# Target scores in fp32r with copies made by POOL and ACT, and a changed order of the output transposes and maxima, in a fused cross-attention and mixture-of-experts kernel

## The chip, the cores and the metric

The kernel runs on one core of a Trainium2 chip. The metric is the device time of one execution in microseconds (us), the median of several runs. Engines are named as in the profile: PE is TensorE (PEld its weight loads), DVE is VectorE, ACT is ScalarE, POOL is GpSimd, SP issues DMAs.

## The reference

All in fp32, for 32 sequences of 128 tokens of width 128, with a context of 128 tokens of width 256 each. The mask is the same for queries and keys.

```
xn  = layernorm(x)
k,v = split((ctx @ W_src.T + b_src) * mask)          # 8 heads of 16
q   = (xn @ W_tgt.T + b_tgt) * mask
s   = q k^T / sqrt(16);  s = -inf where mask == 0
u   = softmax(s) @ v
x   = x + tanh(g_xattn) * ([xn, u] @ W_out.T + b_out)
h   = layernorm(x);  p = softmax(h @ router_w.T)     # 8 experts
top two of p, normalised by their sum -> weights c
x   = x + tanh(g_ffn) * sum_e c_e * gelu(h @ w1[e]) @ w2[e]     # 128 -> 512 -> 128
```

## The kernel before

The program is written engine by engine, with semaphores between them. It has two parts that overlap for a short while.

**Attention** goes in steps (g, k): g counts groups of four sequences, k = 0 to 3 the steps in a group, and the steps of an attention group run from (0, 0) to (9, 1) alone, then six more of them mixed with slots. Each stage of a sequence has a lag in steps: in one step the projection works on sequence n (LAG_PROJ 4), the target scores on n - 1 (LAG_SCORE 5), the source scores on n - 2 (LAG_ST 6), the product with the values on n - 3 (LAG_PV 7), the output transposes and the normalisation on n - 4 (LAG_O 8). Groups are transposed, projected and normalised again with lags 3 (LAG_OUT), 4 (LAG_ROUTE) and 5 (LAG_SEND).

The scores are computed twice. The *target* scores (query on partitions, L1426, with a mask term L1430) are reduced by DVE to the maximum of every row and head, L1205: first the *far* half of the four banks, then the *near* half, which waits for ACT's exponent of the near half of the sequence before. PE transposes the maxima (L1444), ACT copies them with a minus sign into `maxT` in fp32r (L691, `copy_maxima`), PE spreads them over the banks with a 0/1 matrix (L1411, fp32r) and adds the *source* scores (key on partitions, L1416); ACT takes the exponent (L710, near and far). So the target scores serve for the maxima alone, and these cancel in the softmax. `score_block` holds L1411, L1416, L1426 and L1430. Both kinds of scores read `qT` (DVE, L1265) and `kblk` (POOL, L587), the keys of a strip of 32 partitions laid out for two heads with zeros in place of the other's.

A step on PE: transpose xn (L1455), project keys and values (L1461, L1464), transpose the output of the heads (L1473, which DVE then normalises, L1233 and L1236), project query and residual (L1478, L1479), in some steps of a group four matmuls more (L1508 output projection, L1517 router logits, L1491 and L1501 transposes), then L1444, the product with the values (L1532), and the scores. An fp32 matmul stands in the trace as two instructions.

POOL makes kblk in each step, the reciprocal roots of both layernorms (L594, L603), the mask term `pen` (L614) and the addition of the output bias to xs (L624), for which DVE's L1270 waits one group later. From g = 5 on it also sends the normalised rows to the experts' regions in DRAM, `rows`, by indirect DMA (L639), two in a step.

**Feed-forward** goes in 71 slots of 128 rows of one expert: SP loads `xg` from `rows`, PE transposes it (L1564), L1573 and L1586 are the two products with gelu between them (ACT L815), DVE scales (L1331), and POOL sends the results to `picked` (L657). DVE makes the plan of the slots in pieces between its other work. Slots 0 to 24 need the rows of the first four groups, the last 30 slots the rows of all of them. At the end the two results of each token are read back and added.

## Time and profile before

| | |
|---|---|
| median of 3 runs | 334.58 us (333.62 to 334.91) |
| the profiled execution | 335.18 us, its span 333.4 us |
| PE busy | 301.5 us (90%) |
| PEld busy | 267.2 us (80%) |
| DVE busy | 213.8 us (64%) |
| ACT busy | 189.2 us (57%) |
| POOL busy | 202.9 us (61%) |
| mean granted clock of PE | 0.974 |
| DMA | 34.61 MB, mean 104 GB/s |

Busy time says how long an engine had work in it, not that it held the others up. Matmuls are pipelined: a row of several of them is read best by the distance of its start to that of the next row. In a timeline, the bracket behind a row is the time in which the engine was idle before it, and what ended that.

### The profile page before, as it was taken

The numbers are of one execution on the slowest core, as the hardware profiler recorded it, in microseconds if no ns is written. First come the engines' busy times: TensorE is split into PE (matmuls) and PEld (weight loads), VectorE is DVE, ScalarE is ACT, GpSimd is POOL, SyncE is SP. The second block draws the span as 40 slices with busy tenths as digits, with TensorE's granted clock in tenths as the row PEclk, the third lists the DMA queues.
The fourth block names the chain that finished last, engine by engine and source line by source line (L and its number), as shares of the span: only waits on it lengthen the run. The fifth ranks groups of instructions, "written<-read, shape, count | busy, mean of one in ns | idle before, by whom it ended". The sixth has DMA issues, their size and how long they took to land.

```text
span 333.4 us, 11014 instructions
## 1 busy us (share of the span) xinstructions
PE 301.5 (90%) x3649; PEld 267.2 (80%) x3649; DVE 213.8 (64%) x909; ACT 189.2 (57%) x470; POOL 202.9 (61%) x269
## 2 busy tenths in 40 slices
PE   8699899999999999997988979999998999999920
PEld 3577787787878878785778969999998999999910
DVE  3647566679888887889567896336852334335653
ACT  3276758778696886867585427547444444444400
POOL 3523334233686868857455878878878875656850
PEclk9999999999999999999799997999999999999985
DMA  6524612202131211850144122311353442139346
GB/s 217 176 90 160 219 39 66 60 24 96 49 111 53 66 50 49 248 145 31 53 100 113 58 68 79 89 50 50 96 124 95 130 114 78 60 124 307 96 131 189
DMA packets 41237, 34.61 MB, mean 104 GB/s; under 512 B 5044, under 2 KB 36950, under 8 KB 41184
## 3 DMA queue, kind: packets, MB, share of 16 engines
q1 hardware_dynamic: 32608, 23.10, 24.1%
q0 software_dynamic: 4320, 8.47, 7.1%
q10 hardware_dynamic: 4256, 2.36, 2.4%
q8 instruction: 31, 0.51, 0.7%
q14 instruction: 22, 0.18, 0.2%
HBM read 22.35 MB, written 12.01 MB: 103 GB/s over the span
## 4 chain that ended last, share of the span: by engine, by line
PE 46%; POOL 22%; issue 14%; DVE 9%; ACT 4%; DMA 3%; POOLq 0%; SPq 0%; ACTq 0%; DVEq 0%
POOL rows L639 10%; PE ps_sc L1573 9%; POOL picked L657 8%; PE ps_o L1532 4%; PE ps_proj L1586 4%; PE ps_o L1586 4%; PE ps_sc L1416 3%; PE ps_proj L1461 3%; PE ps_sc L1426 3%; PE ps_proj L1464 3%; PE ps_sc L1411 2%; DVE rowmax L1205 2%; ACT xr L781 2%; POOL pscratch L652 2%; PE ps_xT L1455 1%
## 5 line engine op out<-in xcount | busy, mean ns | idle before, releaser
L657 POOL DMA_INDIRECT picked<-yo,xg x71 | 71.5, 1008 | 16.2 <-issue 11.3
L1573 PE MATMUL ps_sc<-xt,w1c 128*128 128x128 f32 x568 | 76.1, 277 | 3.0 <-issue 2.4
L639 POOL DMA_INDIRECT rows<-xr,posi x64 | 63.3, 989 | 18.0 <-issue 18.0
L1573 PEld LDWEIGHTS ps_sc<-xt,w1c 128*128 128x128 f32 x568 | 69.8, 194 | 3.9 <-issue 3.9
L815 ACT ACTIVATE probT<-ps_sc 128x512 f32<-128x512 f32 x71 | 42.5, 598 | 43.0 <-PE ps_sc L1573 43.0
L1205 DVE TENSOR_REDUCE rowmax<-ps_sc 128x4 f32<-128x512 f32 x64 | 43.7, 691 | 26.5 <-PE ps_sc L1430 22.3
L710 ACT ACTIVATE probT<-ps_sc,pencol 128x512 f32<-128x512 f32 x64 | 43.6, 683 | 21.3 <-PE ps_sc L1430 19.1
L587 POOL TENSOR_TENSOR kblk<-kT,headcol 128x256 f32<-128x256 f32 x32 | 19.7, 617 | 51.7 <-ACT kT L739 51.5
L1586 PE MATMUL ps_proj<-w2s,probT 128*128 x288 | 38.9, 279 | 0.0
L1586 PE MATMUL ps_o<-w2s,probT 128*128 x280 | 37.1, 275 | 0.0
L1323 DVE COPY w1c<-w1s 128x512 f32 x71 | 31.6, 448 | 7.1 <-PE ps_sc L1573 2.3
L1586 PEld LDWEIGHTS ps_proj<-w2s,probT 128*128 128x128 f32 x288 | 35.9, 196 | 0.0
L1586 PEld LDWEIGHTS ps_o<-w2s,probT 128*128 128x128 f32 x280 | 34.1, 192 | 0.1
L1331 DVE TENSOR_SCALAR yo<-ps_proj,xg 128x128 f32<-128x128 f32 x36 | 12.5, 348 | 27.6 <-PE ps_proj L1586 27.6
L1331 DVE TENSOR_SCALAR yo<-ps_o,xg 128x128 f32<-128x128 f32 x35 | 12.2, 348 | 27.2 <-PE ps_o L1586 27.2
L1532 PE MATMUL ps_o<-probT,vals 128*32 128x128 f32 x512 | 21.1, 282 | 2.1 <-DVE on L1236 2.0
L1416 PE MATMUL ps_sc<-qT,kblk 32*128 32x128 f32 x512 | 21.8, 287 | 0.0
L1461 PE MATMUL ps_proj<-ctxs,wts 128*128 128x128 f32 x128 | 19.7, 276 | 1.7 <-DVE xs L1270 1.7
L652 POOL TENSOR_TENSOR pscratch<-minus_half 1x1 f32<-1x1 f32 x46 | 12.1, 263 | 13.4 <-DVE yo L1331 12.7
L1461 PEld LDWEIGHTS ps_proj<-ctxs,wts 128*128 128x128 f32 x128 | 18.5, 204 | 2.0 <-issue 2.0
L1464 PE MATMUL ps_proj<-wts,ctxs 128*128 128x128 f32 x128 | 19.5, 275 | 0.0
L1426 PE MATMUL ps_sc<-kblk,qT 32*128 32x256 f32 x256 | 19.5, 379 | 0.0
(166 smaller groups left out, 589.9 us busy)
## 6 DMA issues: line engine op xcount, KB each, us to landing
xg<-rows SPq DMA_DIRECT2D x71, 65.0 KB, 1.8
ctxs<-ctxT SPq DMA_DIRECT2D x32, 128.0 KB, 2.1
xs<-x SPq DMA_DIRECT2D x8, 256.0 KB, 3.1
maskbc<-mask SPq DMA_DIRECT2D x8, 256.0 KB, 3.8
w1s<-w SPq DMA_DIRECT2D x4, 512.0 KB, 3.6
w2s<-w SPq DMA_DIRECT2D x8, 256.0 KB
maskbc<-picked SPq DMA_DIRECT2D x4, 512.0 KB, 6.6
out<-xs ACTq DMA_DIRECT2D x6, 256.0 KB, 2.3
```

Source lines behind the costliest of these rows:

```text
L639: nc.gpsimd.indirect_dma_start(out=rows, out_offset=bass.IndirectOffsetOnAxis(ap=posi[:, i, pick, b:b + 1], axis=0), in_=xr[:, i, pick, b, ...
L657: nc.gpsimd.indirect_dma_start(out=picked, out_offset=bass.IndirectOffsetOnAxis(ap=xg[:, r, D + 1:D + 2].bitcast(I32), axis=0), in_=yo[:, ...
L710: nc.scalar.activation(probT[:, n % 2, heads_of, :].rearrange("p (j i) t -> p j (i t)", i=PAIR), scores[:, banks, SOURCE], ACT.Exp, scale= ...
L815: nc.scalar.activation(hid[:, j % DEEP, :, :], heads(ps_score[j % DEEP][:, :]), ACT.Gelu).then_inc(f_gelu, 1)
L1205: nc.vector.tensor_reduce(rowmax[:, n % 2, banks, 0:PAIR], scores[:, banks, TARGET].rearrange("p j (i s) -> p j i s", i=PAIR), AX.X, ALU.m ...
L1323: nc.vector.tensor_copy(w1c[:, j % DEEP, :], w1s[:, turn["experts"][j % REGS], :].rearrange("p o h -> p (o h)")).then_inc(f_w1, 1)
L1416: last = nc.tensor.matmul(scores[:, j, i * T:(i + 1) * T], kblk[strip, m % KQ, i, :], qT[strip, m % KQ, :], start=False, stop=n is None an ...
L1426: nc.tensor.matmul(scores[:, j, TARGET], qT[strip, n % KQ, :], kblk[strip, n % KQ, :, :], start=m is None, stop=False, skip_group_check=True)
L1461: nc.tensor.matmul(ps_proj[:, 0:T], wsrc[:, c, 0:D], ctxs[:, b, c, :], start=(c == 0), stop=(c == FCH - 1))
L1532: last = nc.tensor.matmul(ps_o[VPAD * q:VPAD * (q + 1), (h // QUADS) * T:(h // QUADS + 1) * T], vals[:, (k - LAG_PV) % 4, h, :], probT[:, ...
L1573: last = nc.tensor.matmul(ps_score[j % DEEP][:, c * 128:(c + 1) * 128], w1c[:, j % DEEP, c * 128:(c + 1) * 128], xt[:, j % XRING, :], star ...
L1586: last = nc.tensor.matmul(ps_y[j % 2][:, 0:D], hid[:, j % DEEP, c, :], w2s[:, e, c, :].rearrange("p o d -> p (o d)"), start=(c == 0), stop ...
```

## The change

- L1426 reads `qTr` and `kblkr`, copies of qT and kblk in fp32r (its line is L1449 in the changed program). ACT makes qTr from qT one step after qT (L747, behind the far exponent and ahead of kT); POOL makes kblkr from kT ahead of kblk (L591, L594). The source scores keep qT and kblk in fp32.
- PE makes the output transposes (before L1473, now L1475) first in a step instead of behind the projections of keys and values.
- DVE does the normalisation (rsum, on) between the far and the near maxima instead of behind both and the placing of picks.
- ACT copies the maxima in steps with k = 0 ahead of kT and vals.
- POOL adds the bias of group 0 to xs ahead of `pen`; DVE's `late_setup` (constants for routing) moves from step (1, 1) to (1, 3).

```diff
@@ pool, step
                     pool.wait_ge(s_k, n + 1)
                     wait(pool, s_sc, n - 2)
                     nc.gpsimd.tensor_tensor(
+                        kblkr[:, r, :, :], kT[:, r, :].unsqueeze(1).broadcast_to([128, PAIR, T]),
+                        headcol[:, :].unsqueeze(2).broadcast_to([128, PAIR, T]), ALU.mult).then_inc(s_kblkr, 1)
+                    nc.gpsimd.tensor_tensor(
                         kblk[:, r, :, :], kT[:, r, :].unsqueeze(1).broadcast_to([128, PAIR, T]),
...
+                G = group(g, 0)
+                if k == 3 and G == 0:
+                    if isinstance(g, int) and g == 0:
+                        pool.wait_ge(s_setup, 3)
+                    pool.wait_ge(s_xn, GROUP * G + GROUP)
+                    nc.gpsimd.tensor_tensor(
+                        xs[:, bass.ds(GROUP * G, GROUP), :], xs[:, bass.ds(GROUP * G, GROUP), :],
+                        bout_g[:, :].unsqueeze(1).broadcast_to([128, GROUP, D]),
+                        ALU.add).then_inc(s_xb, 1)
@@ scalar, step
+                n = sequence(g, k, LAG_SCORE)
+                if n is not None:
+                    act.wait_ge(s_q, n + 1)
+                    wait(act, s_sc, n - 3)
+                    nc.scalar.activation(qTr[:, n % KQ, :], qT[:, n % KQ, :], ACT.Copy).then_inc(s_qr, 1)
...
+                if k == 0:
+                    copy_maxima(g, k)
                 n = sequence(g, k, LAG_PROJ)
                 if n is not None:
                     act.wait_ge(s_proj, n + 1)
+                    wait(act, s_kblkr, n - 3)
                     wait(act, s_kblk, n - 3)
...
-                if k == 0:
-                    copy_maxima(g, k)
@@ vector, step
                     highest(n, FAR, s_max_far)
-                    wait(dve, s_exp_near, n)
-                    highest(n, NEAR, s_max)
...
                         o3[:, :, 0:HD], rsum[:, r, :].unsqueeze(2).broadcast_to([128, HEADS, HD]),
                         ALU.mult).then_inc(s_on, 1)
+                n = sequence(g, k, LAG_SCORE + 1)
+                if n is not None:
+                    wait(dve, s_exp_near, n)
+                    highest(n, NEAR, s_max)
...
-                if (g, k) == (1, 1):
+                if (g, k) == (1, 3):
                     late_setup()
@@ tensor, score_block
                     pe.wait_ge(s_maxT, m + 1)
+                    pe.wait_ge(s_kblk, m + 1)
...
-                    pe.wait_ge(s_kblk, n + 1)
-                    pe.wait_ge(s_q, n + 1)
+                    pe.wait_ge(s_kblkr, n + 1)
+                    pe.wait_ge(s_qr, n + 1)
...
-                        nc.tensor.matmul(scores[:, j, TARGET], qT[strip, n % KQ, :], kblk[strip, n % KQ, :, :],
+                        nc.tensor.matmul(scores[:, j, TARGET], qTr[strip, n % KQ, :], kblkr[strip, n % KQ, :, :],
                                          start=m is None, stop=False, skip_group_check=True)
@@ tensor, step
+                n = sequence(g, k, LAG_O)
+                if n is not None:
+                    pe.wait_ge(s_oT, n + 1)
+                    for h in range(2):
+                        last = nc.tensor.transpose(ps_o[:, h * T:(h + 1) * T], oT[:, h, :], ident[:, :])
+                    last.then_inc(s_o, 1)
                 n = sequence(g, k, LAG_PROJ)
```

PE, from the scores of one step into the next step, before:

```order
L1411 MATMUL ps_sc<-maxT,pick 128x128 x8
L1416 MATMUL ps_sc<-qT,kblk 128x128 x8
L1426 MATMUL ps_sc<-kblk,qT 128x256 x4
L1430 MATMUL ps_sc<-pen,ones_b 128x256 x4
L1455 MATMUL ps_xT<-ident,xn 128x128
L1461 MATMUL ps_proj<-ctxs,wts 128x128 x2
L1464 MATMUL ps_proj<-wts,ctxs 128x128 x2
L1473 MATMUL ps_o<-ident,oT 128x128 x2
```

and with the change:

```order
L1434 MATMUL ps_sc<-maxT,pick 128x128 x8
L1439 MATMUL ps_sc<-qT,kblk 128x128 x8
L1449 MATMUL ps_sc<-kblkr,qTr 128x256 x4
L1453 MATMUL ps_sc<-pen,ones_b 128x256 x4
L1475 MATMUL ps_o<-ident,oT 128x128 x2
L1484 MATMUL ps_xT<-ident,xn 128x128
L1490 MATMUL ps_proj<-ctxs,wts 128x128 x2
L1493 MATMUL ps_proj<-wts,ctxs 128x128 x2
```

The transposes of oT stand directly behind the scores, ahead of the transpose of xn. DVE, one step of k = 2, before (with the semaphores that an instruction waits for: s_sc scores done, s_exp_near the near exponent, s_o the transposes of oT):

```order
L1205 TENSOR_REDUCE rowmax<-ps_sc 128x2x2 [waits s_sc]
L1205 TENSOR_REDUCE rowmax<-ps_sc 128x2x2 [waits s_exp_near]
L1233 RECIPROCAL rsum<-ps_o 128x8 [waits s_on,s_o]
L1236 TENSOR_TENSOR on<-ps_o,rsum 128x128 [waits s_onTp,s_rsum]
L845 MEMSET scratch 128x1 [waits s_x2n,s_x2]
```

and with the change:

```order
L1225 TENSOR_REDUCE rowmax<-ps_sc 128x2x2 [waits s_sc]
L1243 RECIPROCAL rsum<-ps_o 128x8 [waits s_on,s_o]
L1246 TENSOR_TENSOR on<-ps_o,rsum 128x128 [waits s_onTp,s_rsum]
L1225 TENSOR_REDUCE rowmax<-ps_sc 128x2x2 [waits s_exp_near]
L865 MEMSET scratch 128x1 [waits s_x2n,s_x2]
```

The near maxima are now behind the normalisation. POOL in a group that sends rows, steps k = 1 and k = 2, with the change (before, the rows of kblkr are not there, and all else is the same):

```order
L591 TENSOR_TENSOR kblkr<-kT,headcol 128x256 [waits s_sc,s_k]
L594 TENSOR_TENSOR kblk<-kT,headcol 128x256
L601 TENSOR_TENSOR rs<-ve,minus_half 128x4 [waits s_xn,s_ln1]
L605 TENSOR_TENSOR mr<-nm,rs 128x4 [waits s_nm1,s_rs1]
L666 TENSOR_TENSOR pscratch<-minus_half 1x1 [waits s_xr,s_rt,s_pos]
L653 DMA rows<-xr,posi 39168x130 x2
L610 TENSOR_TENSOR rs<-ve,minus_half 128x4 [waits s_x2n,s_ln2]
L614 TENSOR_TENSOR mr<-nm,rs 128x4 [waits s_nm2,s_rs2]
```

(kblkr and kblk stand ahead of L610 once more.) One instruction more stands ahead of everything else that POOL does in a step.

## Rows read from the trace of the kernel before

**Rows 1.** The page, chain that ended last, shares of the span by engine

```profile
PE 46%; POOL 22%; issue 14%; DVE 9%; ACT 4%; DMA 3%; POOLq 0%; SPq 0%; ACTq 0%; DVEq 0%
```

**Rows 2.** PE timeline: start us, us, engine, line, op; in brackets idle before and its releaser

```profile
119.78 0.63 PE L1501 MATMUL ps_xT<-ident,on 128*128 128x128 f32 x4 [0.21 <-ACT maxT L691]
...
131.73 0.28 PE L1430 MATMUL ps_sc<-pen,ones_b 1*128 1x256 bf16 x4
...
134.10 0.64 PE L1532 MATMUL ps_o<-probT,vals 128*32 128x128 f32 x16 [0.16 <-DVE on L1236]
134.67 0.45 PE L1411 MATMUL ps_sc<-maxT,pick 32*128 32x128 f32 x8
134.95 0.66 PE L1416 MATMUL ps_sc<-qT,kblk 32*128 32x128 f32 x16
135.44 0.60 PE L1426 MATMUL ps_sc<-kblk,qT 32*128 32x256 f32 x8
135.88 0.28 PE L1430 MATMUL ps_sc<-pen,ones_b 1*128 1x256 bf16 x4
```

**Rows 3.** Timelines of DVE and ACT, a step without tail and the turn of a group

```profile
132.07 1.43 DVE L1205 TENSOR_REDUCE rowmax<-ps_sc 128x4 f32<-128x512 f32 x2 [0.66 <-PE ps_sc L1430]
...
133.66 0.29 DVE L1236 TENSOR_TENSOR on<-ps_o,rsum 128x128 f32<-128x128 f32 x1
133.87 0.37 ACT L739 ACTIVATE kT<-ps_proj,wts 128x128 f32<-128x128 f32 x1 [0.23 <-PE ps_proj L1479]
...
137.71 0.69 DVE L1205 TENSOR_REDUCE rowmax<-ps_sc 128x4 f32<-128x512 f32 x1 [0.80 <-ACT probT L710]
```

**Rows 4.** POOL timeline in groups that send rows, and DVE taking the sum of L624

```profile
85.35 0.61 POOL L587 TENSOR_TENSOR kblk<-kT,headcol 128x256 f32<-128x256 f32 x1 [4.08 <-ACT kT L739]
...
124.78 0.61 POOL L587 TENSOR_TENSOR kblk<-kT,headcol 128x256 f32<-128x256 f32 x1 [1.52 <-ACT kT L739]
...
130.71 1.04 POOL L603 TENSOR_TENSOR rs<-ve,minus_half 128x4 f32<-128x4 f32 x1 [0.48 <-DVE ve L863]
...
137.62 1.29 POOL L624 TENSOR_TENSOR xs<-xs,bout_g 128x512 f32<-128x512 f32 x1
139.08 0.62 POOL L587 TENSOR_TENSOR kblk<-kT,headcol 128x256 f32<-128x256 f32 x1 [0.17 <-ACT kT L739]
...
141.59 0.28 DVE L1270 TENSOR_TENSOR xs<-ps_proj,xs 128x128 f32<-128x128 f32 x1
```

**Rows 5.** End of attention: PE and SP timelines, landing from the page, one window (last PEclk, DMA)

```profile
158.35 0.30 PE L1444 MATMUL ps_xT<-ident,rowmax 128*128 128x128 f32 x1 [1.48 <-DVE rowmax L1205]
...
164.44 10.35 SPq L535 DMA_DIRECT2D xg<-rows  x13
169.25 0.30 PE L1564 MATMUL ps_xT<-ident,xg 128*128 128x128 f32 x1 [0.36 <-issue]
...
255.93 0.33 PE L1564 MATMUL ps_sc<-ident,xg 128*128 128x128 f32 x1 [0.87 <-DMA xg<-rows]
...
xg<-rows SPq DMA_DIRECT2D x71, 65.0 KB, 1.8
...
160.00:170.00 10.00, 8.67 (x132) 6.58 (x131) 4.95 (x24) 5.40 (x12) 2.97 (x5) 0.87 0.24 63
```

**Rows 6.** Timelines of DVE and PE in the first steps

```profile
10.47 0.29 DVE L1270 TENSOR_TENSOR xs<-ps_proj,xs 128x128 f32<-128x128 f32 x1 [0.38 <-POOL xs L624]
...
16.13 0.30 PE L1444 MATMUL ps_xT<-ident,rowmax 128*128 128x128 f32 x1 [0.77 <-DVE rowmax L1205]
```

**Rows 7.** Groups by line and shape: count | busy us, mean ns | idle before, releaser

```profile
L587 POOL TENSOR_TENSOR kblk<-kT,headcol 128x256 f32<-128x256 f32 x32 | 19.7, 617 | 51.7 <-ACT kT L739 51.5
...
L624 POOL TENSOR_TENSOR xs<-xs,bout_g 128x512 f32<-128x512 f32 x8 | 10.2, 1273 | 2.9 <-ACT xn L704 2.7
...
L691 ACT ACTIVATE maxT<-ps_xT 128x128 fp32r<-128x128 f32 x32 | 8.9, 278 | 5.1 <-PE ps_xT L1444 5.1
```

**Rows 8.** Line L1018 alone: duration ns min/median/max

```profile
L1018 DVE TENSOR_TENSOR placed<-sel,place x8: 224/432/643, 80.7 to 232.9; 128x64 f32<-128x64 f32 x8
```

More of the change, by code:

```diff
@@ L226, in gated_cross_attention_moe @@
         kblk = sb("kblk", [128, KQ, PAIR, T])
+        kblkr = sb("kblkr", [128, KQ, PAIR, T], F32R)
+        qTr = sb("qTr", [128, KQ, T], F32R)
         spare = sb("spare", [128, 3 * GROUP * 2 * D])
@@ L364, in gated_cross_attention_moe @@
         s_kblk = sem("s_kblk")
+        s_kblkr = sem("s_kblkr")
+        s_qr = sem("s_qr")
         s_sc = sem("s_sc")
@@ L619, in step @@
                 G = group(g, 0)
-                if k == 3 and G is not None:
-                    if isinstance(g, int) and g == 0:
-                        pool.wait_ge(s_setup, 3)
+                if k == 3 and G is not None and G > 0:
                     pool.wait_ge(s_xn, GROUP * G + GROUP)
@@ L1216, in step @@
                     highest(n, FAR, s_max_far)
-                    wait(dve, s_exp_near, n)
-                    highest(n, NEAR, s_max)
-                G = group(g, LAG_SEND)
-                if k == 0 and G is not None and not in_slots(G):
-                    if G + 1 in STAGES:
-                        counted(STAGES.index(G + 1))
-                    place_picks(G)
-                G = group(g - 1, LAG_ROUTE)
-                if k == 0 and G is not None and not in_slots(G):
-                    parts[3]()
                 n = sequence(g, k, LAG_O)
@@ L1239, in step @@
                         ALU.mult).then_inc(s_on, 1)
+                n = sequence(g, k, LAG_SCORE + 1)
+                if n is not None:
+                    wait(dve, s_exp_near, n)
+                    highest(n, NEAR, s_max)
+                G = group(g, LAG_SEND)
+                if k == 0 and G is not None and not in_slots(G):
+                    if G + 1 in STAGES:
+                        counted(STAGES.index(G + 1))
+                    place_picks(G)
+                G = group(g - 1, LAG_ROUTE)
+                if k == 0 and G is not None and not in_slots(G):
+                    parts[3]()
                 G = group(g, LAG_SEND)
@@ L1468, in step @@
                     rank(G)
-                n = sequence(g, k, LAG_O)
-                if n is not None:
-                    pe.wait_ge(s_oT, n + 1)
-                    for h in range(2):
-                        last = nc.tensor.transpose(ps_o[:, h * T:(h + 1) * T], oT[:, h, :], ident[:, :])
-                    last.then_inc(s_o, 1)
                 n = sequence(g, k, LAG_PROJ)
```

## The prediction, made before the change was run

> **What bounds the kernel now.** I read the chain that ended last first [rows 1]: TensorE (PE) 46%, POOL 22%, and 14% that is issue. So two engines share the end, and the question is where each of them does. The PE timeline answers for the attention steps, one sequence each, to about 169 us. A step with a tail of four more matmuls (L1508 or L1517) runs without a gap. A step without one runs 131.73 to 135.88, 4.15 us, and loses 0.16 us before L1532 [rows 2]. There the last thing to wait for is DVE: two row maxima and the normalisation follow each other from 132.07 to 133.95 [rows 3]. At the turn from one group of four sequences to the next the order is another: ACT finishes four normalisations and then the near exponent, DVE idles 0.80 us for that (137.71), and PE's L1444 waits for DVE's near maximum [rows 3]. Two groups lie between POOL's kblk at 85.35 and the one at 124.78, so one is 19.71 us. The idle times in POOL's rows say how much room it has once it also sends rows (from 85.35 on): 1.52, 0.48 and 0.17 us for data in a group [rows 4]. After 178 us POOL sends without a wait, and the second half of the feed-forward slots begins only when its last `rows` have landed: PE waits 0.87 us for them at 255.93 [rows 5]. PE then runs to its end without a gap. Hence a gain in attention reaches the end nearly whole, if POOL's part of it comes too.
>
> **The scores in fp32r.** L1426 is 8 instructions from 135.44 to 135.88, 0.44 us; L1416 does 2 x 128 columns as 16 instructions in 0.49 [rows 2]. The only fp32r product is L1411: also 2 x 128 columns, 8 instructions, 134.67 to 134.95, 0.28 us. The new L1426 has 256 columns in 4 instructions. Bounds: L1411's 0.28 would save 0.16; a quarter of 0.44 would save 0.32. I take half, **0.215 us saved per step**, because L1411 halves the instructions of L1416 and its 0.28 contains a start after a wait. The Trainium skill, page "FP8 and Floating Point Precision", section TensorE Precision Notes, says that full fp32 takes four passes and the reduced form only truncates what it reads; one pass would be the 0.32, and is a rival below.
>
> What PE saves is not gained in every step. With a tail it is (0.215). Without a tail the loop closes over DVE: the normalisation now stands ahead of the near maximum. It ends at 133.95 and the maxima at 133.50 [rows 3], so it displaces 0.45 us: the near maximum would end at 133.95, L1444, which waits for it, start near 134.0, and L1532 behind it near 134.2 instead of 134.10. Step: 0.215 - 0.1 = 0.115. The transposes L1473 in front put `ps_o` there in time while DVE is still with the far maximum. At the turn of a group the product saved in the fourth step is lost, since L1444 waits for ACT and DVE; in exchange the first step gains 0.2, because the maxima are copied ahead of kT and vals and L1501's wait of 0.21 on that copy goes [rows 2]. The normalisation then fits into DVE's 0.80. A group with all its extras so gains 3 x 0.215 + 0.2 - 0.1 = **0.75**.
>
> **The start.** POOL does the addition of the bias ahead of `pen`, so DVE's first wait of 0.38 for it goes. `late_setup` leaves DVE's way before its first maxima, and PE's wait of 0.77 for them goes [rows 6]; what ACT has to copy before the maxima is then late next and takes some of it back: I keep 0.55, with 0 and 0.77 as the bounds. Together **0.9**. The same work then lies in the last step of that group, where DVE waits for data: I charge 0.1.
>
> **Sum to the place where POOL begins to send (85 us).** Start 0.9. Then nine saved products (9 x 0.215 = 1.94), six steps over DVE (-0.6), 0.1 for the third group's turn and -0.1 for `late_setup`: 1.3. One full group 0.75, and the next turn 0.215 + 0.2 = 0.4. Sum **3.4**.
>
> **The copies.** qTr on ACT: as L691, 128 x 128 into fp32r, 278 ns [rows 7], beside PE: in the step without a tail ACT is idle 0.23 before kT [rows 3] and starts follow each other closer than they last. It is off the path: L1411 and L1416 stand between it and its use. With that cover gone it would cost 0.28 a step. kblkr on POOL: the same operation as kblk, 617 ns [rows 7], some 0.6 per step. PE needs it only a step later. But POOL's own time in a sending group is 19.71 - 1.52 - 0.48 - 0.17 = 17.54, and with 4 x 0.6 it is **19.9**, longer than the group was, and far longer than the 19.0 that PE would like. From 85.35 to the end of L624 at 138.91 POOL has 2 x 17.54 + (14.13 - 0.48) = 48.7 of work, and now 11 x 0.6 = 6.6 more: 55.3. DVE takes L624's result at 141.59 [rows 4], 56.2 after 85.35. So this stretch can become 0.9 shorter and not the 2 us that PE alone would give: **0.9**. What is late next is DVE's addition to xs and, through ps_proj, PE's projection.
>
> **The end of attention.** In the group before, DVE is given the plan's pieces as well, and PE waits 1.48 us for its maxima at 158.35 [rows 5]. What L1426 saves there is lost, and the normalisation ahead of the near maximum costs its full 0.45; the last L1426 saves 0.2. **-0.25**. After that no instruction is changed: slot 0, POOL's sends and the gate at 255.93 all shift with the last attention step. The load for slot 0 was issued at 164.44 and slot 0 began at 169.25 [rows 5]: with 1.8 us to land there were some 3 us of room. POOL's last rows ahead of it come about 2.5 us earlier (3.4 less the 0.9 us by which its own work now exceeds the idle it had), PE 4, so 1.5 are left.
>
> **Total: 3.4 + 0.9 - 0.25 = 4.05 us.** The profiled execution took 335.18 (span 333.4 and 1.8 around it), so 331.1 for it; it stands 0.6 above the median of 334.58, so I forecast **330.5**. With fp32r at its dear bound (0.16) the sum is 3.15 and the time 331.4.
>
> **The rivals.** (a) fp32r runs at a quarter. Then 3.2 at the end of the third group, 4.8 by 85 us, 0.9 in POOL's stretch and -0.1 after: 5.5, **329.1**. For: 256 columns, and the pass rule. Against: L1411 shows no quarter. 0.22. (b) fp32r saves nothing at 256 columns: 0.9 - 0.6 + 0.1 + 0.2, then 0.4, then -0.45: 0.55, **334.0**. Against it is L1411. 0.07. (c) **Slower: kblkr is dear.** POOL is the bound from 85 us, and each further 0.1 us of kblkr costs 11 x 0.1. With price p the gain is 10.6 - 11p; it is gone at p = 0.97, and at L624's 1273 ns [rows 7], the dearest elementwise operation there (twice the elements), it is -3.4: **338.0**. Against: ACT writes fp32r in 278 ns [rows 7] where its fp32 output kT of the same size takes 0.37 us [rows 3], so fp32r as an output has no price of its own there. 0.09. (d) POOL in DVE's way. L1018, with two operands in SBUF, takes 224 ns or 643 [rows 8]; it is slow where POOL's `pen` runs beside it. If one such operation a group lies under the added kblkr where DVE has no room (the fourth step, and the end of attention), 8 x 0.42 = 3.3 are lost: **333.8**. Against: the fourth step leaves 0.3 before the near maximum. 0.08. The Trainium skill, page "SBUF — State Buffer", section SBUF: two separate sides, describes this as an exclusive lock of a port pair that DVE and GpSimd share, held for the whole instruction; by that rule the added POOL work is a cost to DVE too. The two durations agree with it. (e) The clock: it falls from 2.4 to 1.2 GHz after PE's idle 1.48, and the mean of 160 to 170 is 0.87 [rows 5]. That is 2.6 us at the lower level, 1.3 us of PE's work lost. One such stretch more gives **331.8**, one less 329.2. 0.08 for one more.
>
> **How the numbers follow.** My forecast, with the uncertainty of its terms, 0.46; (a) 0.22, (b) 0.07, (c) 0.09, (d) 0.08, (e) 0.08. The range reaches from (a) with a spared stretch of clock, 329.1 - 1.3 = 327.8, to (b), 334.0. About 0.5% (1.7 us) is what a measurement can tell from no change: faster is below 332.9. That is the forecast, (a) and (e), 0.76, less a little for an unseen wait: 0.74. Same 0.17; slower 0.09.
>
> **What would show it.** The new L1426 in 0.22 us from its first start to L1430's; a step without a tail in 4.0 us; groups of 19.0 us before 85 and near 19.9 from 104 to 140, with POOL never waiting for ACT's kT there and DVE's addition to xs waiting for POOL; L1444 before 16 us without its wait; slot 0 four microseconds earlier, and the same distance from it to the end. I am wrong if kblkr takes 0.9 or more, if groups stay at 19.7 before 85 us, or if the distance from slot 0 to the end moves by over 1 us.

## The result, and the profile after

| | before | after |
|---|---|---|
| median, us | 334.60 (20 runs, 332.93 to 335.54) | 333.55 (20 runs, 332.01 to 334.64) |
| ratio | | 0.9972, 95% interval 0.9959 to 0.9986 |
| profiled execution, us | 335.18 | 334.15 |
| its span, us | 333.4 | 332.3 |

The change is faster by 0.28%, 0.9 us by the ratio and 1.05 by the medians. I had forecast 4.05 us, a median of 330.5. By the prediction's own bound of 332.9 this is "same", to which it gave 0.17. One execution among the experiments, 336.73 us of late_back, was in the slower state and is left out of its ratio. In the numbered lines of the changed kernel L1411, L1416, L1426, L1430, L1444 are now L1434, L1439, L1449, L1453, L1467; L1455 and L1461 are L1484 and L1490; L1018, L1028 are L1038, L1048; the sum with bout, L624, is L638; kblkr and kblk are L591 and L594.

From the page of the changed kernel:

```profile
span 332.3 us, 10883 instructions
PE 296.3 (89%) x3521; PEld 266.6 (80%) x3521; DVE 219.0 (66%) x909; ACT 194.0 (58%) x502; POOL 220.5 (66%) x301
PEclk9997999999999999999799997999999999999995
```

TensorE's granted clock now dips in the fourth slice too. To find where the time went I took the start of every transpose of xn (L1455 before, L1484 after) from PE's timeline: the distance of two is one step of PE. "Tail" means the four matmuls more that some steps have. The same table serves the experiments; the last column is the distance from the transpose of step (1,2) to that of (8,3), 29 steps.

| us | (1,2) | (2,0) | (2,1) | no tail (5,3) | tail (5,1) | turn (4,0) | turn (6,0) | (6,1) | (7,1) | (8,1) | 29 steps |
|---|---|---|---|---|---|---|---|---|---|---|---|
| before | 5.04 | 4.15 | 4.14 | 4.15 | 4.81 | 5.94 | 5.94 | 4.81 | 4.80 | 4.98 | 138.66 |
| after | 4.41 | 5.83 | 4.94 | 3.96 | 4.51 | 5.65 | 5.64 | 6.55 | 5.40 | 5.74 | 138.02 |
| late_back | 5.34 | 3.87 | 4.20 | 3.96 | 4.50 | 5.65 | 5.64 | 5.86 | 5.40 | 5.74 | 135.59 |
| xs_first | 4.41 | 5.38 | 4.20 | 3.96 | 4.51 | 5.65 | 5.64 | 4.51 | 4.51 | 5.98 | 134.90 |
| one_kblk | 4.41 | 4.96 | 4.20 | 3.96 | 4.51 | 5.64 | 5.64 | 4.92 | 4.93 | 5.50 | 134.11 |
| order_only | 4.39 | 4.92 | 4.20 | 4.17 | 4.82 | 5.72 | 5.72 | 4.81 | 4.81 | 4.81 | 138.17 |
| fp32r_only | 5.34 | 3.85 | 3.84 | 4.13 | 4.52 | 5.94 | 6.32 | 6.00 | 6.01 | 7.87 | 142.20 |
| one_near | 4.40 | 4.78 | 3.81 | 4.12 | 4.51 | 5.72 | 5.98 | 4.51 | 4.51 | 4.94 | 133.91 |
| filler | 4.41 | 4.91 | 4.20 | 3.96 | 4.51 | 5.62 | 5.63 | 5.86 | 5.92 | 6.47 | 137.19 |
| direct | 4.41 | 5.40 | 4.20 | 3.96 | 4.51 | 5.64 | 5.63 | 5.99 | 4.67 | 5.91 | 135.72 |
| load_only | 5.33 | 4.15 | 4.15 | 4.15 | 4.81 | 5.94 | 7.57 | 4.81 | 4.80 | 5.14 | 143.65 |
| best1 | 4.41 | 3.87 | 4.20 | 3.96 | 4.51 | 5.64 | 6.07 | 4.51 | 4.51 | 4.51 | 132.16 |
| best4 | 4.40 | 3.88 | 4.19 | 3.97 | 4.51 | 5.63 | 5.96 | 4.51 | 4.51 | 4.51 | 132.23 |

Read the first two rows. Undisturbed steps gain 0.30 (tail), 0.29 (turn) and without a tail 0.19 in the fourth step of a group and 0.28 elsewhere ((2,2) falls from 4.15 to 3.87); the group from (4,0) takes 5.65 + 2 x 4.51 + 3.97 = 18.64 us, where it took 19.72. Five steps lose all of it: measured against undisturbed steps of the same kind (3.87, 4.20 and 4.51) they are 1.96, 0.74, 2.04, 0.89 and 1.23 us too long, 6.9 us together.

In the five steps PE waits or runs slowly. PE timeline of the changed kernel (start, duration; in brackets idle before, and its releaser):

```profile
24.29 0.30 PE L1467 MATMUL ps_xT<-ident,rowmax 128*128 128x128 f32 x1 [1.58 <-issue]
...
27.13 1.06 PE L1490 MATMUL ps_proj<-ctxs,wts 128*128 128x128 f32 x4
...
101.99 0.68 PE L1490 MATMUL ps_proj<-ctxs,wts 128*128 128x128 f32 x4 [1.50 <-DVE xs L1292]
...
120.24 0.37 PE L1449 MATMUL ps_sc<-kblkr,qTr 32*128 32x256 f32 x4
120.45 0.29 PE L1453 MATMUL ps_sc<-pen,ones_b 1*128 1x256 bf16 x4
...
121.57 0.68 PE L1490 MATMUL ps_proj<-ctxs,wts 128*128 128x128 f32 x4 [0.36 <-DVE xs L1292]
...
158.55 0.30 PE L1467 MATMUL ps_xT<-ident,rowmax 128*128 128x128 f32 x1 [2.19 <-DVE rowmax L1225]
```

L1449 to L1453 is 0.21 us (before 0.44 from L1426 to L1430 [rows 2]), so fp32r does its part. The waits are for DVE; at 24.29 the bracket names no releaser, but L1467 reads the maxima, and DVE ends the near ones just then. What DVE does there, in its timeline:

```profile
20.16 0.45 DVE L923 COPY padrow<-integers 128x2 int32<-128x2 int32 x1
20.65 1.24 DVE L925 TENSOR_SCALAR regions<-tables 128x8 f32<-128x8 f32 x1
...
97.40 0.16 DVE L1022 TENSOR_TENSOR xr<-topp,tw 128x8 f32<-128x8 f32 x1
97.59 2.61 DVE L1038 TENSOR_TENSOR placed<-sel,place 128x64 f32<-128x64 f32 x1
...
101.57 0.27 DVE L1292 TENSOR_TENSOR xs<-ps_proj,xs 128x128 f32<-128x128 f32 x1
...
118.77 2.21 DVE L1048 CAST posi<-pos 128x8 int32<-128x8 f32 x1
```

No row names a wait; the operations themselves are long: 128x8 elements in 1.24 and 2.21 us. POOL's timeline beside it:

```profile
19.39 0.61 POOL L591 TENSOR_TENSOR kblkr<-kT,headcol 128x256 fp32r<-128x256 f32 x1 [2.53 <-ACT kT L761]
19.96 0.61 POOL L594 TENSOR_TENSOR kblk<-kT,headcol 128x256 f32<-128x256 f32 x1
20.59 1.27 POOL L638 TENSOR_TENSOR xs<-xs,bout_g 128x512 f32<-128x512 f32 x1
...
97.28 0.96 POOL L653 DMA_INDIRECT rows<-xr,posi  x1 [0.30 <-issue]
98.27 1.28 POOL L638 TENSOR_TENSOR xs<-xs,bout_g 128x512 f32<-128x512 f32 x1
99.50 0.61 POOL L591 TENSOR_TENSOR kblkr<-kT,headcol 128x256 fp32r<-128x256 f32 x1
100.07 0.60 POOL L594 TENSOR_TENSOR kblk<-kT,headcol 128x256 f32<-128x256 f32 x1
...
119.08 1.29 POOL L638 TENSOR_TENSOR xs<-xs,bout_g 128x512 f32<-128x512 f32 x1
120.31 0.62 POOL L591 TENSOR_TENSOR kblkr<-kT,headcol 128x256 fp32r<-128x256 f32 x1
120.88 0.61 POOL L594 TENSOR_TENSOR kblk<-kT,headcol 128x256 f32<-128x256 f32 x1
```

Each long operation ends with one of POOL's: 21.89 behind the addition that ends at 21.86; 100.20 and 120.98 just after kblkr ends and kblk begins (100.07 to 100.11, 120.88 to 120.93). DVE does not get in between the addition and kblkr. After PE's wait at 24.29 comes a stretch at the lower level of its clock: four projections take 1.06 us at 27.13 and 0.61 elsewhere, and the mean granted clock of 16 to 32 us is 0.89 (before 1.00). That is the 0.74 of step (2,1), and 0.43 of the 1.96 of (2,0): the kernel direct, whose edit does not touch these steps, has the same wait without a fall of the clock (16 to 32 us: 1.00), and its steps are 5.40 and 4.20. Its rows:

```profile
20.34 1.27 DVE L926 TENSOR_SCALAR iota<-tables 128x79 f32<-128x79 f32 x1
23.92 0.30 PE L1466 MATMUL ps_xT<-ident,rowmax 128*128 128x128 f32 x1 [1.59 <-issue]
```

xs_first is the same (1.58 us at 23.87, 1.00; 5.38 and 4.20). So 1.17 us of the 6.9 are clock, in this execution and not in every one. The groups by line say how common the long operations are (before, these two took 179 and 433 ns in the mean) (count | busy us, mean ns | idle before):

```profile
L1048 DVE CAST posi<-pos 128x8 int32<-128x8 f32 x8 | 5.8, 728 | 1.0 <-DVE pos L1044 0.5
L1038 DVE TENSOR_TENSOR placed<-sel,place 128x64 f32<-128x64 f32 x8 | 4.2, 524 | 0.3
```

The end of attention lost the rest. From the last transpose of xn (151.83 before, 150.72 after) to slot 0 (169.25 [rows 5], 169.24) it was 17.4 us and is 18.5. DVE has no idle time there from 144.6 to 158.4, so the normalisation ahead of the near maximum counts whole (0.43, from 157.33 to 157.76), and one of its operations is held again, for 0.61 us instead of 0.15, under kblkr and kblk (153.91 to 155.09):

```profile
154.51 0.61 DVE L979 TENSOR_TENSOR topp<-top,linv 128x8 f32<-128x8 f32 x1
```

So at slot 0 the profiled execution had gained nothing. The 1.1 us by which its span ended earlier came after that: PE's gate at 255.62 instead of 255.93, and DVE's last wait for the gathered rows 5.45 instead of 6.33 us; both are DMA.

### The profile page after: what moved, and what is told of

Its sections match the earlier page's. It is cut to its first block, busy times and chain, and to the rows that moved or that the text cites. A ratio compares the mean times of both kernels' runs of the same rounds, so it can differ in the third digit from the quotient of the medians.

```text
span 332.3 us, 10883 instructions
## 1 busy us (share of the span) xinstructions
PE 296.3 (89%) x3521; PEld 266.6 (80%) x3521; DVE 219.0 (66%) x909; ACT 194.0 (58%) x502; POOL 220.5 (66%) x301
## 4 chain that ended last, share of the span: by engine, by line
PE 44%; POOL 22%; issue 16%; DVE 8%; ACT 5%; DMA 3%; POOLq 0%; SPq 0%; ACTq 0%; DVEq 0%
POOL rows L653 10%; PE ps_sc L1596 9%; POOL picked L671 8%; PE ps_proj L1609 4%; PE ps_o L1609 4%; PE ps_o L1555 3%; PE ps_proj L1490 3%; PE ps_proj L1493 3%; PE ps_sc L1439 3%; PE ps_sc L1434 2%; PE ps_proj L1501 2%; PE ps_o L1475 2%; ACT xr L801 2%; DVE rowmax L1225 2%; PE ps_proj L1502 2%
## 5 line engine op out<-in xcount | busy, mean ns | idle before, releaser
L591 POOL TENSOR_TENSOR kblkr<-kT,headcol 128x256 fp32r<-128x256 f32 x32 | 19.7, 616 | 39.1 <-ACT kT L761 38.8
L1490 PE MATMUL ps_proj<-ctxs,wts 128*128 128x128 f32 x128 | 20.4, 283 | 3.9 <-DVE xs L1292 3.9
L1439 PE MATMUL ps_sc<-qT,kblk 32*128 32x128 f32 x512 | 21.6, 285 | 0.0
L1490 PEld LDWEIGHTS ps_proj<-ctxs,wts 128*128 128x128 f32 x128 | 17.3, 196 | 4.9 <-issue 4.9
L594 POOL TENSOR_TENSOR kblk<-kT,headcol 128x256 f32<-128x256 f32 x32 | 19.6, 613 | 0.0
```

The source lines that it names most:

```text
L1439: last = nc.tensor.matmul(scores[:, j, i * T:(i + 1) * T], kblk[strip, m % KQ, i, :], qT[strip, m % KQ, :], start=False, stop=n is None an ...
L1490: nc.tensor.matmul(ps_proj[:, 0:T], wsrc[:, c, 0:D], ctxs[:, b, c, :], start=(c == 0), stop=(c == FCH - 1))
```

## The experiments

Theory 1: POOL's element-wise work holds up DVE's small operations, and since kblkr the work comes where DVE's placing of rows and `late_setup` stand. Rival 2: POOL is simply full. Rival 3: the new order of DVE's work is at fault. Each kernel is the change with the edit shown, if nothing else is said. The runs were made in three sets, each with the kernel before beside it (median 333.67 us for late_back, xs_first, one_kblk and order_only; 334.98 for fp32r_only, one_near, filler and best1; 334.96 for direct, load_only, best3 and best4) and without the change. So a time is compared with that of the change, 0.9972 of before, by the ratios; medians of different sets can differ by 1.3 us for that reason alone. The steps come from one execution each, and those of the change from one at a clock of 0.970.

**late_back**

```diff
-                if (g, k) == (1, 3):
+                if (g, k) == (1, 1):
                     late_setup()
```

> The change with one part undone: DVE's late_setup again in step (1,1), where it stood before. In the trace of the change the set-up's small operations took 1.24 us (regions) and 0.45 us (padrow) instead of 0.16 and 0.15, POOL's kblkr, kblk and xs+bout running back to back at that time, and the two steps of PE behind them took 5.83 and 4.94 us where their kind takes 3.9 to 4.2. Theory 1 (POOL's element-wise work holds DVE's small operations up, and late_setup was moved into it): both steps fall to 3.9 to 4.4, the time by 1.5 to 3 us, to 330.5 to 332. Rival (the two long steps have another cause, the clock or the order of PE's work): no change, 333.5 within 0.5.

332.78 us, ratio to before 0.9965 (0.9942 to 0.9988). The expected range was 330.5 to 332. The profiled span is 329.7, against 332.3, but this was the fastest of its twelve executions, and that of the change the fifth slowest of twenty. Steps (2,0) and (2,1) fall to 3.87 and 4.20 and (1,2) rises to 5.34, sum -1.8; regions takes 159 ns. (6,1) falls to 5.86 by a shift of some tenths between POOL and DVE. So the two long steps come from the place of `late_setup`. How much of that is kblkr's, one_kblk shows: with the set-up in (1,3) and no kblkr, (2,0) is still 4.96. The time is hardly moved: by the ratios 0.2 us below the change, which cannot be told from none. Of the 1.8 in the steps 1.17 are clock, and over all executions this kernel has the clock of the change, 0.971 in the mean.

**xs_first**

```diff
-                if k == 3 and G == 0:
+                if k == 3 and G is not None:
                     ...
                     nc.gpsimd.tensor_tensor(xs..., bout_g..., ALU.add)
                     ...
                     scatter(G, SENDS[k])
-                if k == 3 and G is not None and G > 0:
-                    ...
```

> The change with POOL's addition of bout to four sequences put ahead of the scatters of step k = 3 in every group, not behind them: POOL has exactly the same work. Theory 1 (DVE's placed and posi, 2.61, 2.21 and 1.78 us long in the steps (6,1), (7,1), (8,1), wait for POOL's 1.28 us addition and the kblkr behind it): they now run while POOL issues scatters and take 0.2 to 0.5; these steps fall from 6.55, 5.40 and 5.74 to 4.5 to 4.9, and the time falls by 2 to 4 us, to 330 to 331.5. Rival 2 (POOL is simply full, 19.7 us of work a group): nothing changes by an exchange of two of its pieces, 333.5 within 0.5, or slower by up to 1 since the last scatters leave later.

331.96 us, 0.9935 (0.9908 to 0.9963), 1.2 us below the change by the ratios and 0.5 above the expected range. POOL has the same work (220.4 us busy, 220.5 in the change), so rival 2 would see nothing move. Instead:

```profile
95.93 0.23 DVE L1031 TENSOR_TENSOR placed<-sel,place 128x64 f32<-128x64 f32 x1
96.08 0.16 DVE L1035 TENSOR_TENSOR before<-before,picks 128x8 bf16<-128x8 bf16 x1
```

```profile
94.16 1.26 POOL L620 TENSOR_TENSOR xs<-xs,bout_g 128x512 f32<-128x512 f32 x1
95.58 1.01 POOL L646 DMA_INDIRECT rows<-xr,posi  x1 [0.17 <-issue]
```

DVE places its rows while POOL issues a scatter, and nothing is held. (6,1) and (7,1) are 4.51, 2.9 us less than in the change; (2,0) and (2,1) are lower by 1.19, mostly by the clock. (8,0) and (8,1) are not cured (6.10 and 5.98): there DVE's `tw` is held, 1.56 us.

**one_kblk**

```diff
-                    nc.gpsimd.tensor_tensor(kblkr[:, r, :, :], kT..., headcol..., ALU.mult).then_inc(s_kblkr, 1)
-                    nc.gpsimd.tensor_tensor(kblk[:, r, :, :], kT..., headcol..., ALU.mult).then_inc(s_kblk, 1)
+                    nc.gpsimd.tensor_tensor(kblk[:, r, :, :].bitcast(F32R), kT..., headcol..., ALU.mult).then_inc(s_kblk, 1)
```

> The change, but POOL makes the masked keys once, as fp32r, and the source scores read the same buffer as fp32 (so the source scores use keys rounded to fp32r). POOL's work is that of before. Theory 1 and rival 2 both: POOL has idle time again in every group, the steps (6,1), (7,1) and (8,1) fall to 4.5 to 4.9, the turn of group 1 in part; the time falls by 2.5 to 4.5 us, to 329 to 331. Rival 3 (the lost time lies in the order of DVE's work, not in POOL): no change, 333.5 within 0.5.

329.47 us, 0.986 (0.9829 to 0.9892): what kblkr costs beyond its use is 3.7 us by the ratios. (PE reads this kblk in both score products.) (6,1) and (7,1) are 4.92 and 4.93, (8,1) is 5.50, not 4.5 to 4.9: some operations still meet the addition of bout. So does the set-up in (1,3), and (2,0) is 4.96, 1.09 above its kind. DVE, then POOL:

```profile
20.58 1.13 DVE L926 TENSOR_SCALAR jump_rows<-jump 128x32 f32<-128x32 f32 x1
133.57 0.74 DVE L1001 TENSOR_TENSOR tw<-tinv,tgates 128x4 f32<-128x4 f32 x1
```

```profile
20.41 1.26 POOL L633 TENSOR_TENSOR xs<-xs,bout_g 128x512 f32<-128x512 f32 x1 [0.64 <-ACT xn L713]
133.00 1.28 POOL L633 TENSOR_TENSOR xs<-xs,bout_g 128x512 f32<-128x512 f32 x1
134.23 0.61 POOL L589 TENSOR_TENSOR kblk<-kT,headcol 128x256 fp32r<-128x256 f32 x1
```

`jump_rows` is held to 21.71, just behind the addition, and `tw` to 134.31, although kblk follows the addition at once.

**order_only**

```diff
-                        nc.tensor.matmul(scores[:, j, TARGET], qTr[strip, ...], kblkr[strip, ...], ...)
+                        nc.tensor.matmul(scores[:, j, TARGET], qT[strip, ...], kblk[strip, ...], ...)
```

with kblkr and qTr gone. 

> The change without fp32r: target scores in fp32 again, no kblkr, no qTr, all the moved pieces kept. If fp32r is worth the 0.21 to 0.3 us a step that the trace shows, and POOL's extra work costs about 3.5 us: 31 x 0.25 = 7.8 lost, 3.5 won, so 336 to 338. If the moved pieces carry what gain there is (0.115 in a step without a tail, the start 0.9): 333 to 334. Rival 3: as slow or slower than before, 334.5 to 335.5, with DVE's steps as long as in the change.

334.23 us, 0.9998 (0.9976 to 1.0021): between the ranges. The moved pieces alone are worth nothing: (1,2) gains 0.65, a turn 0.22, and `late_setup` gives 0.77 back at (2,0), with no kblkr in the kernel (`jump_rows` is held under the addition of bout there too, 1.07 us). A step without a tail takes 4.17, with the normalisation ahead. The set against the change gives what fp32r saves in place: 0.30 in a step with a tail and in (2,2) (4.17 to 3.87), 0.21 in the fourth step of a group, 0.08 in a turn. No step of the sending groups is disturbed, so the new order by itself (rival 3) makes no long step there.

**fp32r_only** is the kernel before with kblkr and qTr, their waits and the fp32r product, and no moved piece.

> The other half of the change alone: the kernel before with target scores in fp32r (kblkr on POOL, qTr on ACT), and none of the moved pieces. Theory 1 (fp32r is worth 0.21 us in a step without a tail, 0.30 in one with a tail, 0.08 in a turn; POOL's late addition and its kblkr hold DVE's small operations up at the turns of the sending groups): steps with a tail 4.5, turns 5.9, one or more of the steps (6,1), (7,1), (8,1) at 5 to 6.5; the set-up stands at (1,1) and costs 0.9 or less; time 331.5 to 333.5. If the order of DVE's work and not POOL caused the long steps: none of them over 4.9, time 329 to 331.

337.78 us, 1.0089 (1.0053 to 1.0124): slower than the kernel before, and 4 us outside what I expected. The steps with a tail are 4.51 as in the change, but turns from (6,0) on take 6.1 to 6.3 and (6,1), (7,1), (8,1) 6.00, 6.01 and 7.87. DVE's COPY of numbers into xr takes 2.15 us at 98.64, under the addition (98.91) and kblkr (100.13). The profiled execution is the slowest of the six (339.89 us, clock 0.956, 0.89 from 16 to 32 us and 0.79 from 144 to 176), so its steps overstate the median. What the moves are worth depends on fp32r: nothing without it, 3.9 us with it by the ratios. Which of the moves does that was not tried apart.

**one_near** is one_kblk with `highest(n, NEAR, s_max)` ahead of the normalisation.

> The kernel of one_kblk, with DVE's near maximum ahead of the normalisation again, as before the change. My prediction held that a step without a tail falls from 4.15 to 4.0 because the normalisation runs ahead of the near maximum; the run order_only (normalisation ahead, fp32 scores) showed 4.17. If the prediction's reason holds: steps without a tail 4.1 to 4.2, time 331 to 332. If the pace there is set by PE and the order of DVE is worth nothing: 3.96 to 4.0 and, at the end of attention, where DVE is never idle, the last near maximum 0.5 us earlier: 329 to 329.6.

329.62 us, 0.9866 (0.9829 to 0.9904), not to be told from one_kblk. The order matters a little, by kind of step: 4.12 instead of 3.96 in (5,3), but 3.81 instead of 3.88 in (3,2); turns 5.98 instead of 5.64 from (6,0) on. It is paid back: (6,1) and (7,1) fall to 4.51, and from the last transpose to slot 0 it is 17.3 us, not 17.8. Both my readings were half right.

**filler** is one_kblk with a memset on POOL in every step:

```diff
+                    nc.gpsimd.memset(fill[:, r, :, :], 0.0).then_inc(s_fill, 1)
                     nc.gpsimd.tensor_tensor(kblk[:, r, :, :].bitcast(F32R), ...)
```

> The kernel of one_kblk with a memset of 128x256 fp32 on POOL (into a buffer that nobody reads) ahead of kblk in every step, for POOL's time without a read of SBUF. If any work of POOL on SBUF holds DVE's small operations up and fills POOL: like the change itself, steps (6,1), (7,1), (8,1) at 5.4 to 6.5, time 332 to 334. If only operations that read SBUF do: the held operations stay as in one_kblk (placed 377 ns in the mean), (6,1) and (7,1) at 4.9, time 329.3 to 330.5.

333.19 us, 0.9945 (0.9921 to 0.997). A memset of 317 ns that nobody reads costs 2.8 us against one_kblk by the ratios, 3.1 in the 29 steps. DVE, then POOL, in the turn to (6,1):

```profile
95.20 1.76 DVE L1005 TENSOR_TENSOR tw<-tinv,tgates 128x4 f32<-128x4 f32 x1
```

```profile
94.51 0.96 POOL L652 DMA_INDIRECT rows<-xr,posi  x1 [0.30 <-issue]
95.49 1.28 POOL L637 TENSOR_TENSOR xs<-xs,bout_g 128x512 f32<-128x512 f32 x1
96.70 0.32 POOL L592 MEMSET fill<- 128x256 f32 x1
96.97 0.61 POOL L593 TENSOR_TENSOR kblk<-kT,headcol 128x256 fp32r<-128x256 f32 x1
```

`tw` (128x4) is held to 96.96, where the memset ends and kblk begins, and not to 96.77, the end of the addition; the turns at 115.25 and 135.56 are the same (1.84 and 1.64 us). So an operation that only writes SBUF keeps DVE out as well, behind the addition. `placed` stayed at 376 ns in the mean, as expected for the rival; `tw` was what rose.

**direct**

```diff
-                nc.vector.tensor_reduce(pos[:, :, :], placed[:, :, :, :], AX.X, ALU.add)
-                nc.vector.tensor_copy(posi[:, box, :, :], pos[:, :, :])
+                nc.vector.tensor_reduce(posi[:, box, :, :], placed[:, :, :, :], AX.X, ALU.add)
```

> The change with one small operation of DVE taken away: the sum that gives the positions writes posi as whole numbers itself, and the conversion behind it (L1048, 0.72 us in the mean in the change, up to 2.21) is gone. POOL's work and PE's are those of the change. Theory 1 (operations of DVE of this kind are held while POOL's addition and kblkr run back to back): (7,1) and (8,1), where the conversion was the one held, fall from 5.40 and 5.74 to 4.5 to 5.2; (6,1), where placed was held, stays near 6.5 or 5.9; time 0.8 to 2 us below the change, 331.5 to 332.7. Rival 2 (POOL is full and DVE waits for it through semaphores only): the steps stay at 5.40 and 5.74, the time at 333.2 to 333.6.

331.27 us (four executions), 0.9888 (0.9873 to 0.9903), 2.8 us below the change by the ratios, for one conversion of 128x8 numbers whose own work is 0.17 us. That is more than its steps account for: the 29 steps are 2.30 shorter, but 1.17 of this are the clock in (2,0) and (2,1), and 1.1 belong to the edit. (6,1) falls from 6.55 to 5.99 and (7,1) from 5.40 to 4.67; (8,1) does not fall (5.91). What takes the wait's place is seen at (7,1):

```profile
116.45 0.22 DVE L1047 TENSOR_REDUCE posi<-placed 128x8 int32<-128x64 f32 x1
118.27 0.29 DVE L1291 TENSOR_TENSOR xs<-ps_proj,xs 128x128 f32<-128x128 f32 x1 [1.26 <-POOL xs L638]
```

DVE reaches its addition to xs and waits there for POOL's. At (8,1) that wait is 1.73 us (137.98). So rival 2 has a part: POOL's addition is late, and the hold makes it worse by stopping DVE ahead of work that does not need it.

**load_only** is the kernel before with kblkr made into a buffer that nobody reads.

> The kernel before with nothing of the change but kblkr's work on POOL: the product 128x256 is made in every step into a buffer that nobody reads. fp32r_only took 337.8 with fp32r's gain in it. If kblkr's 0.6 us a step is what costs there, this one gives up fp32r's 0.2 to 0.3 us a step as well, but its steps are longer, so POOL (19.7 us of work a group against 19.5 to 19.7) is late less often: 336 to 341. If the kernel before had room for it, as my prediction assumed: 334.5 to 335.5.

342.11 us, 1.0228 (1.0201 to 1.0255), just beyond the expected range. Nothing of the change is in it but 0.61 us on POOL in each step, and the turns (6,0), (7,0), (8,0) take 7.57, 7.42, 7.41. DVE, then POOL:

```profile
120.40 2.19 DVE L994 TENSOR_TENSOR tw<-tinv,tgates 128x4 f32<-128x4 f32 x1
```

```profile
119.74 0.96 POOL L645 DMA_INDIRECT rows<-xr,posi  x1 [0.30 <-issue]
120.72 1.27 POOL L630 TENSOR_TENSOR xs<-xs,bout_g 128x512 f32<-128x512 f32 x1
121.95 0.61 POOL L590 TENSOR_TENSOR kblkr<-kT,headcol 128x256 fp32r<-128x256 f32 x1
122.52 0.60 POOL L593 TENSOR_TENSOR kblk<-kT,headcol 128x256 f32<-128x256 f32 x1
```

The kernel before, in a turn of the same kind, DVE and then POOL:

```profile
118.91 0.33 DVE L987 TENSOR_TENSOR tw<-tinv,tgates 128x4 f32<-128x4 f32 x1
```

```profile
117.93 1.28 POOL L624 TENSOR_TENSOR xs<-xs,bout_g 128x512 f32<-128x512 f32 x1
119.38 0.62 POOL L587 TENSOR_TENSOR kblk<-kT,headcol 128x256 f32<-128x256 f32 x1 [0.17 <-ACT kT L739]
```

This is the price of kblkr in the kernel before: 7 us by the medians of one set. The profiled execution, the fastest of the six, shows 4.7 of it (335.18 to 339.89), 4.6 of them in the three turns; the other five had clocks of 0.964 to 0.972 where it had 0.973. Of the group's 19.7 us POOL was busy or issuing in 17.5; room in the sum did not mean room in the place. Nor is POOL full here: a group takes 21.2 us (kblkr at 106.68 and 127.87), and POOL waits 1.48 of them for kT.

**best1** is one_kblk with the edit of xs_first, and `late_setup` cut in three:

```diff
+                if (g, k) == (1, 1):
+                    late_setup()
+                if (g, k) == (1, 2):
+                    late_second()
                 if (g, k) == (1, 3):
-                    late_setup()
+                    late_third()
```

> Three edits on the change: masked keys made once (one_kblk), the addition of bout ahead of the scatters (xs_first), and late_setup cut into three parts in the steps (1,1), (1,2) and (1,3). Steps (6,1), (7,1), (8,1) at 4.5, 4.5 and at most 5; the start's 5.34 or 4.96 step at 4.2 to 4.4: 1.5 to 2.5 us below one_kblk's 329.5, so 327 to 328. If the gains overlap (both remove the same wait): 329 to 329.5.

328.03 us, 0.9796 (0.976 to 0.9832). (2,0) is 3.87 with (1,2) at 4.41: cut up, the set-up costs nothing. (6,1), (7,1), (8,1) are all 4.51. Turns of the sending groups are 6.0, where one_kblk had 5.64 to 5.71: under the addition, which now stands there, `tsum` is held (1.23 us at 110.51), in (6,0) the two `sel` ahead of it (1.42 us together at 91.25).

**best3** and **best4** add the near maximum first from (8,3) on, and then the direct positions:

```diff
+                    if ending(g, k):
+                        highest(n, NEAR, s_max)
```

> best1, with DVE's near maximum ahead of the normalisation again from step (8,3) on, where DVE has no idle time: one_near's last step ended 0.47 us earlier after its last transpose. 0.3 to 0.6 us below best1 (328.0): 327.4 to 327.8. If only the first of them matters less: the same as best1.

> best3, with the positions written directly as in direct. posi's conversion takes 0.35 us in the mean in best1 and DVE waits 0.46 us ahead of it in step (8,0): 0.2 to 0.8 us below best3, 326.8 to 327.4; or, if those waits are hidden by now, the same as best3.

best3: 327.69 us, 0.9786 (0.9773 to 0.9799), as expected, but not to be told from best1's 0.9796. best4: **325.0 us, 0.9715 (0.9693 to 0.9737)**, 2.9% below the kernel before, 2.6% below the change, and beyond the expected range. Part of best4's lead is clock: three of its five executions had a mean of 0.980 to 0.981. At 0.971 best3 took 327.78 and best4 326.89, at 0.965 they took 329.14 and 327.34, so the direct positions are worth some 0.9 to 1.8 us, an estimate from two pairs of executions.

## Why the prediction was wrong, point by point

The sign was right and the size was not: 4.05 us forecast, 0.9 measured. In the profiled execution the change is 1.38 us ahead where POOL begins to send (83.97 against 85.35), not 3.4. From there to DVE's taking of L624's sum (140.86 against 141.59) it takes 56.9 us, longer than before (56.2) and not 0.9 shorter. From there to slot 0 it loses 0.7 more, and slot 0 starts where it did. Two things failed: the place to which `late_setup` was moved, and the price of kblkr, which was taken from POOL's sum alone. The steps:

- **"The same work then lies in the last step of that group, where DVE waits for data: I charge 0.1."** It cost 1.96 + 0.74 us in (2,0) and (2,1). Part of it is not kblkr's at all: with no kblkr the place still costs 1.09 (one_kblk, (2,0) 4.96) or 0.77 (order_only), since POOL's addition of bout runs there and holds one of the set-up's operations for over 1 us. With kblkr ahead of the addition it is 1.53 (direct, 5.40), and the stretch at the lower clock that followed PE's wait in the profiled execution adds 0.43 + 0.74. That stretch is rival (e), at 0.08; direct and xs_first had the same wait and no fall, so it comes in some executions. The mechanism of rivals (d) and (e) stood in my own text, and I did not ask it of the place to which the work was moved.
- **Rival (d), "8 x 0.42 = 3.3 are lost", at 0.08.** Its mechanism is what happened. That its 333.8 is near the measured 333.55 is luck, for its size was composed wrongly: not eight holds of 0.42 but in the main three of 1.8 to 2.6 and one of 1.2, since a hold can last through POOL operations that follow each other without a gap. I took 643 ns [rows 8] for the dearest case; L1018 never stood under two of POOL's operations there, and the same trace has DVE's two `sel` at 1.37 us together (76.46), under the addition, where other pairs take 0.28. With POOL's work unchanged, xs_first and direct stand at 0.9935 and 0.9888 of before, the change at 0.9972. The Trainium skill, page "SBUF — State Buffer", section SBUF: two separate sides, names such a mechanism, an exclusive lock of a port pair that DVE and GpSimd share. The runs agree with it in kind; the page has the pair taken for one whole instruction, and here DVE was kept out through two in a row (2.61 us at 97.59).
- **"So this stretch can become 0.9 shorter", from 85.35 on.** The throughput was right: from 105.06 to 124.80 two kblkr of the same place in their groups are 19.74 us apart, 19.9 forecast, and POOL does not wait for kT there. The consequence was not: load_only shows 7 us for kblkr in the kernel before, one_kblk 3.7 in the change. I had let DVE wait for POOL only at its addition to xs, where one semaphore says so.
- **fp32r "0.215 us saved per step" was too low.** In place it was 0.30 in most steps and 0.21 in the fourth of a group. L1449 takes 0.21 instead of 0.44, and the product ahead of it 0.41 instead of 0.49 to the next start. Half-way between the bounds was the wrong choice; the cheap bound, 0.32 (rival (a)), is nearer.
- **Without a tail "0.215 - 0.1 = 0.115".** It gained 0.28, and 0.19 in the fourth step of a group. I subtracted 0.1 for the normalisation ahead of the near maximum; order_only (4.17, where it was 4.15) shows 0.02 for it, and with fp32r in place the moved order is even worth 0.16 in the fourth step of a group (one_near 4.12).
- **The turn, "+0.2".** Right: 0.22 in order_only, 0.29 with fp32r. So a full group outside POOL's way gained 1.08 and not 0.75.
- **"The start ... Together 0.9."** DVE's maxima and PE's L1467 lost their waits, (1,2) fell by 0.63; the change is 1.1 ahead at step (1,3), so the 0.9 was about right, but for the 2.7 us above.
- **"The end of attention: -0.25."** It was -1.1: the 0.45 for the normalisation was right, but an operation held for 0.46 longer came on top (together PE's wait there grew from 1.48 to 2.19 us), and L1449 gained nothing there either, since PE waits for DVE.
- **"The same distance from slot 0 to the end."** It moved by 1.1 us (164.15 to 163.06 of the span), by DMA waits, which was a sign of being wrong that I had named. It is the whole gain of the profiled pair, two executions that say nothing on the medians. Whether the 0.9 of the medians lies before or behind slot 0 no run shows.
- The sum at the dear bound of fp32r, "3.15", is itself off: fourteen savings less 0.055 each leave 3.3.

## What to carry to other kernels

An engine's idle time in a group is not room for more work: ask what stands beside the new work on the engine with which it shares SBUF's access. Small SBUF-to-SBUF operations of DVE (copies, casts, products; here 0.17 us became up to 2.6) just ahead of something that PE waits for should not lie beside a row of POOL's element-wise operations; move either by a few instructions, let POOL issue DMAs in that time, or fold the small operation into a reduce. When two pieces of a change each do nothing or harm alone (order_only 0.9998, fp32r_only 1.0089) and gain together, time the parts before dropping either.

## What the runs showed of the hardware that was not expected

- A hold of DVE can span several POOL operations. In the change, fp32r_only, filler and load_only it lasted 2.61, 2.15, 1.76 and 2.19 us, and each time DVE passed only after the POOL operation behind the addition of bout. These four began before the addition's recorded start, by 0.68, 0.27, 0.29 and 0.32 us, while a scatter was still being issued. It is not always so: in one_kblk `tw` passed between the addition and kblk (134.31). Two shorter holds of the change ended as kblkr began, behind a scatter (`tsum` 0.58 at 94.03, `sel_b` 0.59 at 114.88); yet small operations beside an issue that another issue follows ran at full speed (0.23 and 0.16 at 95.93 and 96.08 in xs_first). What decides this is open.
- A memset on POOL, which reads nothing, takes part in it (filler: `tw` 752 ns in the mean, 408 in one_kblk). Without the addition too: `nm` at 87.08 took 0.73 us instead of 0.17: it began beside a scatter and ended just behind the memset (87.46 to 87.78).
- Which DVE operations are held is sharp. These are the ones that began under POOL's addition, kblkr, kblk or `pen` with more than 0.3 us of it left, in all fourteen profiles. Held: `placed` (21 times, 0.52 to 0.64 us for 0.23), `tsum` (21 times, 0.60 to 1.24 for 0.15), the cast of topi (20 times, 0.35 to 0.59 for 0.18). Not held: the reduce to pos (12 times, 0.21 to 0.22), the reciprocal `tinv` (10 times, 0.17), the statistics of the layernorm (32 times, 0.28 to 0.29), and what reads PSUM (rowmax 59 times, 0.67 to 0.69; `on` 18 times, 0.29).
- Most of the scatter between executions of one kernel goes with the granted clock: best3 took 325.91 us at a mean of 0.979, 327.78 at 0.971 and 329.14 at 0.965. The change's 20 executions had a mean of 0.971, and the kernel before 0.974 to 0.976 in the three sets of experiments; by best3's 0.23 us for 0.001, some 0.7 to 1.2 us of the missing gain is an estimate of the clock's share.
- The same wait of PE is followed by a fall of the clock in one execution and not in another: 1.58 us at 24.29 in the change (16 to 32 us: 0.89), 1.59 at 23.92 in direct (1.00). At the end of attention it is 2.19 us in the change (160 to 168 us: 0.85), 1.75 in best3 and 1.98 in order_only, and there the clock stays at 1.00 from 144 to 176.
